# Attention kernel: the softmax shift by four reductions on VectorE, the token queries on ScalarE and GpSimd, one more pair sum on GpSimd

### What is the reference?

```python
# one layer: x is (4, 128, 512), ctx is (4, 2048, 512), 16 heads of 32
def xattn(x, k, v, w_proj, b_proj):
    scores = jnp.einsum('bthd,bshd->bhts', q, k)      # q and k each scaled by 32 ** -0.25
    w = jax.nn.softmax(scores, axis=-1)
    out = jnp.einsum('bhts,bshd->bthd', w, v).reshape(B, T, W)
    return out @ w_proj.T + b_proj
x = x + xattn(layernorm(x), ctx, ctx, w_proj, b_proj)
x = x + gated_scan_block(layernorm(x))                # attn_* weights
x = x + mixture_of_experts(layernorm(x))              # 8 experts, top 2, 2 shared
```

### What was edited?

The negated maxima are written straight into the float16 column of the queries by a first reduction, and once more in float32 by a second. A third reduction, over one element, negates the float16 part again; a fourth adds the two and writes the float16 rest. They replace one reduction, one cast and one subtraction. The two casts and the subtraction of `token_queries` leave VectorE: ScalarE writes both high copies in one instruction, GpSimd subtracts. `PLAIN` is now one step, so GpSimd makes seven pair sums of a group instead of six, and TensorE has one set of direct denominators instead of two. `MAXIMA` gives the pairs 4, 5, 3 and 4 tiles (4, 4, 3 and 5 before). The loop of TensorE is cut into two functions; the order of its calls is the same as before.

```diff
--- before.py
+++ after.py
@@ -149,7 +149,7 @@
     q1 = temp("q1", [KS, 2, HG, P], F16)
     q2 = temp("q2", [KM, 2, HG, P], F16)
     mx = temp("mx", [P, HG, HG], F32)
-    negm = temp("negm", [P, HG], F32)
+    negm = temp("negm", [P, HG, 2], F32)
     rden = temp("rden", [P, P], F32)
     ones = temp("ones", [P, HD], F32)
     for h in reversed(scoped):
@@ -214,7 +214,8 @@
     xn_done = sem("xn_done")
     xb_done = sem("x_plus_b_proj")
     win_done = sem("win_scaled")
-    xs_step = sem("xs_step")
+    xs_hi = sem("queries_high")
+    xs_lo = sem("queries_low")
     qT_ready = sem("queries_transposed")
     q1_done = sem("queries_copied")
     sh_ready = sem("shifted_transposed")
@@ -294,10 +295,10 @@
     stored = sem("stored")
 
 
-    PLAIN = (3, 7)
+    PLAIN = (7,)
     SUMS = [hs for hs in range(HS) if hs not in PLAIN]
     NS, ND = len(SUMS), len(PLAIN)
-    MAXIMA = (range(5, 9), range(9, 13), range(13, MB), range(0, 5))
+    MAXIMA = (range(4, 8), range(8, 13), range(13, MB), range(0, 4))
 
     def sums(n):
 
@@ -313,6 +314,10 @@
     def block_of(k):
         h, k = divmod(k, 2 * HG)
         return k // 2, 2 * h + k % 2
+
+    def queries_of(j):
+        q = xn[:, :, :].rearrange("p b (c n) -> p (b c) n", c=C)[:, j, :].rearrange("p (a d) -> p a d", a=HG)
+        return q, xs[:, j % 2, :, :]
 
     def maxima_in(i, p):
         j = i + 1 + p // 3
@@ -451,6 +456,14 @@
             act.activation(q2[:, j % 2, :, :], half_bank(6 + j % 2)[0:KM, 512:1024]
                            .rearrange("k (a t) -> k a t", a=HG), ACT.Copy).then_inc(q2_done, 1)
 
+        def queries_high(j):
+            q, z = queries_of(j)
+            act.wait_ge(xn_done, j // C + 1)
+            if j >= 2:
+                act.wait_ge(sh_ready, j - 1)
+            act.activation(z[:, :, 0:2 * HD].rearrange("p a (r d) -> p a r d", r=2),
+                           q.unsqueeze(2).broadcast_to([P, HG, 2, HD]), ACT.Copy).then_inc(xs_hi, 1)
+
         def exponent(n):
             act.wait_ge(st_done, n + 1)
             if n >= 4:
@@ -467,6 +480,8 @@
             split_keys(0, h)
         act.wait_ge(eps_set, 2)
         root(ln1_var, 1, 0, 1)
+        queries_high(0)
+        queries_high(1)
         for h in range(2):
             split_keys(1, h)
         root(ln1_var, B, 1, B)
@@ -477,6 +492,7 @@
         take_shifted(0)
         exponent(0)
         exponent(1)
+        queries_high(2)
         for i in range(G):
             for p in range(HS // 2):
                 for n in scores_in(i, p):
@@ -487,6 +503,8 @@
                     split_keys(i + 3, p)
                 if p == 2 and i + 1 < G:
                     take_shifted(i + 1)
+                if p == 3 and i + 3 < G:
+                    queries_high(i + 3)
 
         def split_first(m):
             act.wait_ge(w_in[0][m], 16)
@@ -593,11 +611,19 @@
         pool.memset(trih[:, 1, :], 1.0).then_inc(one_set, 1)
         pool.memset(eps[:, 0:1], EPS).then_inc(eps_set, 1)
         pool.memset(eps[:, 1:2], EPS * 1e-8).then_inc(eps_set, 1)
+        def queries_low(j):
+            q, z = queries_of(j)
+            pool.wait_ge(xs_hi, j + 1)
+            pool.tensor_tensor(z[:, :, 2 * HD:KS], q, z[:, :, 0:HD], ALU.subtract).then_inc(xs_lo, 1)
+
         for a in range(2, HG):
             split_keys(0, a)
+        queries_low(0)
+        queries_low(1)
         for j in range(1, 3):
             for a in range(HG):
                 split_keys(j, a)
+        queries_low(2)
 
         def pair_sum(n):
             pool.wait_ge(exp_done, n + 1)
@@ -619,6 +645,8 @@
                 if hs in (3, 5) and i + 3 < G:
                     for a in range(hs - 3, hs - 1):
                         split_keys(i + 3, a)
+                if hs == HS - 1 and i + 3 < G:
+                    queries_low(i + 3)
         add_bias()
         pool.wait_ge(xb_done, B)
         pool.memset(zero[:, :], 0.0).then_inc(zero_set, 1)
@@ -681,16 +709,6 @@
             link(dve.bn_stats(st6[:, b, :], src[:, b, :]))
             dve.bn_aggr(mv[:, b, :], st6[:, b, :]).then_inc(done, 1)
 
-        def token_queries(j):
-            q = xn[:, :, :].rearrange("p b (c n) -> p (b c) n", c=C)[:, j, :].rearrange("p (a d) -> p a d", a=HG)
-            z = xs[:, j % 2, :, :]
-            if j >= 2:
-                dve.wait_ge(sh_ready, j - 1)
-            dve.tensor_copy(z[:, :, 0:HD], q).then_inc(xs_step, 1)
-            dve.tensor_copy(z[:, :, HD:2 * HD], q).then_inc(xs_step, 1)
-            dve.wait_ge(xs_step, 3 * j + 1)
-            dve.tensor_tensor(z[:, :, 2 * HD:KS], q, z[:, :, 0:HD], ALU.subtract).then_inc(xs_step, 1)
-
         def take_max(j, k):
             a, q = block_of(k)
             dve.wait_ge(m_ready, MB * j + k + 1)
@@ -698,13 +716,14 @@
 
         def shift(j):
             dve.wait_ge(m_taken, MB * (j + 1))
-            dve.tensor_reduce(negm[:, :], mx[:, :, :], AX.X, ALU.max, negate=True).then_inc(mx_step, 1)
-            dve.wait_ge(mx_step, 3 * j + 1)
             z = xs[:, j % 2, :, :]
-            dve.tensor_copy(z[:, :, KS:KS + 1], negm[:, :].unsqueeze(2)).then_inc(mx_step, 1)
-            dve.wait_ge(mx_step, 3 * j + 2)
-            dve.tensor_tensor(z[:, :, KS + 1:KM], negm[:, :].unsqueeze(2), z[:, :, KS:KS + 1], ALU.subtract)\
-                .then_inc(mx_step, 1)
+            dve.tensor_reduce(z[:, :, KS:KS + 1], mx[:, :, :], AX.X, ALU.max, negate=True).then_inc(mx_step, 1)
+            dve.tensor_reduce(negm[:, :, 0:1], mx[:, :, :], AX.X, ALU.max, negate=True).then_inc(mx_step, 1)
+            dve.wait_ge(mx_step, 4 * j + 1)
+            dve.tensor_reduce(negm[:, :, 1:2], z[:, :, KS:KS + 1], AX.X, ALU.max, negate=True).then_inc(mx_step, 1)
+            dve.wait_ge(mx_step, 4 * j + 3)
+            with nc.allow_low_precision(reason="the sum of two terms is exact and rounded once"):
+                dve.tensor_reduce(z[:, :, KS + 1:KM], negm[:, :, :], AX.X, ALU.add).then_inc(mx_step, 1)
 
         def invert(i):
             dve.wait_ge(den_done, NS * (i + 1))
@@ -735,8 +754,6 @@
         dve.wait_ge(roots, 1)
         first_normed(0, 1)
         dve.wait_ge(xn_done, 1)
-        token_queries(0)
-        token_queries(1)
         dve.wait_ge(x_in, 16)
         first_norm(1, B)
         for k in range(MB):
@@ -744,7 +761,6 @@
         shift(0)
         for j, k in maxima_in(-1, 3):
             take_max(j, k)
-        token_queries(2)
         dve.wait_ge(roots, 2)
         first_normed(1, B)
         dve.wait_ge(xn_done, B)
@@ -766,8 +782,6 @@
                     divide(i - 1)
                 if p == 2 and i + 1 < G:
                     shift(i + 1)
-                if p == 3 and i + 3 < G:
-                    token_queries(i + 3)
         invert(G - 1)
         divide(G - 1)
 
@@ -955,7 +969,7 @@
     @blk.tensor
     def _(pe):
         def queries(j):
-            pe.wait_ge(xs_step, 3 * j + 3)
+            pe.wait_ge(xs_lo, j + 1)
             if j >= 3:
                 pe.wait_ge(o_free, j - 2)
             for a in range(HG):
@@ -975,7 +989,7 @@
                       start=True, stop=True).then_inc(m_ready, 1)
 
         def shifted(j):
-            pe.wait_ge(mx_step, 3 * j + 3)
+            pe.wait_ge(mx_step, 4 * j + 4)
             pe.wait_ge(q1_done, min(j + 2, G))
             for a in range(HG):
                 mm = pe.transpose(half_bank(6 + j % 2)[0:KM, 512 + a * P:512 + (a + 1) * P], xs[:, j % 2, a, :],
@@ -1034,34 +1048,39 @@
         for k in range(MB):
             max_scores(0, k)
         shifted(0)
-        for i in range(-1, G):
-            for p in range(HS // 2):
-                if i < 0 and p < 3:
-                    continue
-                tenants = maxima_in(i, p)
-                for j, k in tenants[0:2]:
+        def first_products(i, p):
+            tenants = maxima_in(i, p)
+            for j, k in tenants[0:2]:
+                max_scores(j, k)
+            for a, n in enumerate(scores_in(i, p)):
+                scores(n)
+                if p == 1 and a == 0 and i + 2 < G:
+                    queries(i + 2)
+                for j, k in tenants[2 + a:3 + a]:
                     max_scores(j, k)
-                for a, n in enumerate(scores_in(i, p)):
-                    scores(n)
-                    if p == 1 and a == 0 and i + 2 < G:
-                        queries(i + 2)
-                    for j, k in tenants[2 + a:3 + a]:
-                        max_scores(j, k)
-                for j, k in tenants[4:]:
-                    max_scores(j, k)
-                if i < 0:
-                    continue
-                done = [HS * i + 2 * p, HS * i + 2 * p + 1]
-                for n in (done[0] - 2, done[1] - 2):
-                    if n >= 0 and not is_plain(n):
-                        denominators(n)
-                for n in done:
-                    values(n)
-                for n in done:
-                    if is_plain(n):
-                        direct_denominators(n)
-                if p == 2 and i + 1 < G:
```

(24 more changed lines are left out.)

### Where does the old version spend its time?

The page is one execution under the profiler, slowest core; times in us unless marked ns, Lnnn a source line. Parts: engine busy times, 40 slices in busy tenths (PEclk is TensorE's granted clock), DMA queues, the critical chain, the costliest instruction groups (busy, mean ns, idle before and its releaser), DMA issues.

```text
span 575.6 us, 16203 instructions
## 1 busy us (share of the span) xinstructions
PE 484.5 (84%) x6987; PEld 339.7 (59%) x6987; DVE 445.1 (77%) x635; ACT 327.4 (57%) x344; POOL 254.1 (44%) x230
## 2 busy tenths in 40 slices
PE   0468988889888898888998984879799999999993
PEld 0025666657666666665666561734488888887641
DVE  3576888888888888888872489888359999999416
ACT  3245655667556666557556253555349888888310
POOL 2356656777567676576546550456101110110050
PEclk9999989999899999899999996798899999999998
DMA  8696877677877778656599513239748999998143
GB/s 257 124 297 204 241 231 200 170 211 221 240 208 187 186 216 254 203 116 180 144 324 403 219 62 146 74 128 412 279 151 304 421 418 417 415 419 352 38 130 109
DMA packets 48252, 133.98 MB, mean 233 GB/s; under 512 B 6450, under 2 KB 31282, under 8 KB 37426
## 3 DMA queue, kind: packets, MB, share of 16 engines
q1 hardware_dynamic: 44500, 120.88, 64.7%
q0 software_dynamic: 3680, 12.06, 5.8%
HBM read 96.74 MB, written 11.01 MB: 187 GB/s over the span
## 4 chain that ended last, share of the span: by engine, by line
DVE 46%; PE 31%; issue 8%; DMA 8%; POOL 4%; ACT 2%; SPq 1%; DVEq 0%; ACTq 0%
DVE mx L697 17%; DVE ws L776 8%; PE bank L974 4%; PE bank L1009 4%; DMA kt<-in_keysT 4%; PE bank L994 3%; POOL xs_rows L651 3%; DVE xs L706 3%; PE bank L1018 3%; PE bank L1074 2%; DVE xs L690 2%; DVE rden L714 2%; DMA wst<-in_ffw 2%; DVE xs L704 2%; PE bank L1026 2%
## 5 line engine op out<-in xcount | busy, mean ns | idle before, releaser
L697 DVE TENSOR_REDUCE mx<-bank 128x1 f32<-128x512 f32 x256 | 163.3, 684 | 50.3 <-PE bank L974 49.2
L462 ACT ACTIVATE pt<-bank 128x1024 f32<-128x1024 f32 x128 | 128.2, 1023 | 81.7 <-PE bank L994 80.1
L606 POOL TENSOR_TENSOR ps<-pt 128x512 f32<-128x512 f32 x96 | 121.2, 1275 | 85.0 <-ACT pt L462 83.9
L776 DVE SCALAR_TENSOR_TENSOR ws<-wst,ws 128x2048 f16<-128x2048 f32 x51 | 116.5, 2301 | 2.3 <-ACT ws L501 2.1
L974 PE MATMUL bank<-kstk,q 96*128 96x512 f16 x256 | 95.0, 413 | 21.3 <-DVE mx L697 9.2
L501 ACT ACTIVATE ws<-wst 128x2048 f16<-128x2048 f32 x48 | 90.5, 1904 | 9.8 <-PE bank L1214 6.6
L587 POOL TENSOR_TENSOR kl<-kt,kh 128x512 f16<-128x512 f32 x62 | 70.5, 1160 | 40.3 <-ACT kh L432 40.3
L994 PEld LDWEIGHTS bank<-q,kstk 98*128 98x128 f16 x1024 | 69.0, 100 | 32.5 <-ACT q L451 12.9
L994 PE MATMUL bank<-q,kstk 98*128 98x128 f16 x1024 | 81.2, 225 | 5.5 <-ACT q L451 4.9
L1146 PE MATMUL bank<-xt,ws 128*128 128x128 f16 x480 | 81.2, 219 | 0.1
L1148 PE MATMUL bank<-xt,ws 128*128 128x128 f16 x480 | 81.2, 219 | 0.0
(11 more groups left out here) (163 smaller groups left out, 706.1 us busy)
## 6 DMA issues: line engine op xcount, KB each, us to landing
wst<-in_ffw SPq DMA_DIRECT2D x51, 1024.0 KB, 10.3
kt<-in_keysT SPq DMA_DIRECT2D x16, 1024.0 KB, 5.4
kstk<-kh SPq DMA_DIRECT2D x128, 128.0 KB, 3.1
v<-in_vals SPq DMA_DIRECT2D x16, 1024.0 KB, 6.5
kstk<-kl SPq DMA_DIRECT2D x64, 128.0 KB, 2.8
xs_rows<-biases SPq DMA_DIRECT2D x15, 256.0 KB, 3.1
x_tok<-xs_rows POOLq DMA_DIRECT2D x15, 256.0 KB, 8.6
ys_rows<-xn POOLq DMA_DIRECT2D x15, 256.0 KB, 6.9
```

The lines of the kernel that those rows point to most:

```text
L462: act.activation(pt[:, n % 4, :, :, :].rearrange("p j a t -> p (j a t)"), bank[:, 2 * (n % 2):2 * (n % 2) + 2, :].rearrange("p j n -> p (j ...
L606: pool.tensor_tensor(ps2[:, sums(n) % 4, :, :], pt[:, n % 4, 0, :, :], pt[:, n % 4, 1, :, :], ALU.add)\
L697: dve.tensor_reduce(mx[:, a, q:q + 1], bank[:, 4 + k % 2, :], AX.X, ALU.max).then_inc(m_taken, 1)
L776: dve.scalar_tensor_tensor(ws[:, home_of(q), 1, m, :, :].rearrange("p c n -> p (c n)"), wst[:, q % 2, m, :, :].rearrange("p c n -> p (c n) ...
```

### How long did it take before?

| | |
|---|---|
| time, median of 3 runs | 576.8 us (575.64 to 578.02) |
| profiled execution: time, span | 577.4 us, 575.6 us |
| busy: TensorE, VectorE, ScalarE, GpSimd | 484.5, 445.1, 327.4, 254.1 us |
| mean granted TensorE clock | 0.966 |
| stretch of 190 to 215 us: TensorE, VectorE, ScalarE, GpSimd busy | 22.38, 20.97, 17.16, 18.61 of 25 us |
| the reciprocals of two groups in a row start at | 136.11 and 154.75 us |

### What did the forecast say?

The prediction took TensorE as nearly full in the attention, 22.38 of 25 us. Its terms, 1.38 + 0.28 + 0.2 = 1.86 us for 15 groups, 28 us less 2, gave 26 us saved: 551 us, between 543 and 563 (8 in 10).

### Did it help?

The edit saved 4.4% of the run time.

The changed kernel takes 551.28 us (median of 4 runs, 549.51 to 553.85) against 577.4 us (4 runs) before: a ratio of 0.9556, 95% interval 0.951 to 0.9601. The profiled execution took 551.84 us, its span is 550.0 us.

What follows compares the result with a forecast made beforehand.

Steps and rivals of the forecast that it cites:

- The shift on the path: Transposes on TensorE wait 1.38 us a group for the shift; four reductions, 0.8 us with gaps, take nearly all away.
- The cause of the slowness: The shift's cast (885 ns) and subtraction (1042 ns) on VectorE look like a wait for GpSimd, whose additions last 1275 ns.
- VectorE's queries: Queries taken off VectorE, about 1.9 us a group, only end the backlog behind TensorE's wait for maxima: 0.28 us each.
- The pair sum: One set of direct denominators on TensorE, 0.62 us, becomes one of summed denominators, 0.42 us: 0.2 us a group.
- The total: Over 15 groups, 1.86 us each makes 28 us; less 2 us for replacement waits, 26 us.
- the reserve: 2 us taken off for waits replacing the old ones: the shifted queries' copy and key copies through the DMA queues.
- The way to the other side: GpSimd, with later sums, holds back exponents and key splits, costing 0.5 us a group net, 584 us; slower 0.03.

### Why was the prediction right?

The forecast was 551 us, between 543 and 563 us; 551.28 us was measured. The main cause of the gain: two tiny VectorE instructions on the path, a cast and a subtraction of four elements a partition that turn the maxima into the shift, waited in the steady groups for a running GpSimd instruction; TensorE waited for them 1.46 us in each undisturbed group. The reductions that replace them, tensor_reduce instructions, don't wait for GpSimd. With that replacement alone the kernel took 557.05 us against 576.16 us.

**The shift on the path.** The prediction read that TensorE waits 1.38 us a group for the shift, and expected four reductions of 170 ns to take it all away. Measured: the four end within 0.59 us (the prediction had added them up to 0.8 us, which changed nothing), the wait is gone from the list, and an undisturbed group with this change alone takes 16.01 us instead of 17.53, 1.52 us less. The step was right. The average of 1.38 us had hidden that an undisturbed group waits 1.46 us and the last ones less.

**The cause of the slowness.** The prediction argued from the likeness of durations that the cast and the subtraction wait for GpSimd; this is now shown. In the trace of before each slow one ends 0.02 to 0.05 us after a GpSimd instruction. With the pair sums near the shift taken off GpSimd and given to TensorE, the unchanged subtraction took 0.18 us in place of 1.19, and the time fell from 576.16 to 567.8 us although TensorE got 0.73 us a group more to do. The Trainium skill, page "SBUF — State Buffer", section "Who interferes with whom", states that VectorE and GpSimd share one pair of ports under an exclusive lock held for a whole instruction, that casts in a two-port mode, and operations with two SBUF inputs against a reading GpSimd, contend for it, and that tensor_reduce never does on trn2. What this case can show agrees: in the kernel before the cast lasts up to 0.96 us and the subtraction up to 1.19 us, each 0.18 us where GpSimd is idle, and the reductions stay at 0.16 to 0.18 us while GpSimd works on two key splits in a row, 2.28 us. The ports themselves, and the mode that the cast ran in, no trace here shows.

**VectorE's queries.** Taking the casts and the subtraction that split the queries off VectorE was priced at the backlog of maxima that they cause, 0.28 us a group, not at the 1.9 us that they last. Moved alone, they gave 0.20 us a group (17.53 to 17.33) and 3.3 us in all. The step was right in kind and a little large.

**The pair sum.** One more step whose denominators GpSimd prepares was priced at 0.62 - 0.42 = 0.2 us of TensorE. On top of the other two parts it gives, with the new split of the maxima, 0.20 us a group (15.80 to 15.60). The whole run gained more, 556.62 to 551.28 us, and 3.3 us of that lie before the first reciprocal.

What the prediction did not see is that this part also moves GpSimd's instructions in time. With the old shift put back into the changed kernel, the other parts took 14.6 us off, not the 6 us expected. There the cast and the subtraction waited for two GpSimd instructions that ended sooner, and TensorE waited 0.78 instead of 1.46 us in most groups, but 2.21 us in four of twelve; this makes 2.7 us less in the twelve. Another 3.5 us lie before the first reciprocal, and about 2 us in fewer clock dips of the profiled execution. So the parts don't add up one by one: alone, the shift gives 19.1 us and the other parts 14.6 us; together they give 26 us. The overlap is 7.6 us. By the traces, and as an estimate, it is made up of that 2.7 us, of the late key copies, which cost 6.3 us with all parts together, 2.4 us with the shift alone and nothing with the other parts alone, and of some 1 us at the start.

**The total.** The terms came to 1.86 us a group and an undisturbed group gained 1.93 us. But that the sum of 28 us less 2 us for new waits came out within 1 us is in part luck. The new wait was named rightly (key copies through the DMA queue), and cost 6.3 us, in seven groups, three times the reserve; with the value loads left out after the second group these waits were gone and the kernel took 545.46 us. The sum also counted 15 equal groups, and the last three intervals gained 2.5 us together instead of 5.6. This was made up: the first reciprocal comes 3.9 us earlier, which was not in the sum, and in the profiled executions clock dips cost three groups of before 1.1 us each and one group of after 1.6 us (19.00 - 15.60 - 1.77). The prediction also called 18.6 us the time of a steady group; that was one with a clock dip, an undisturbed one takes 17.53 us. No term of the sum hung on it.

**The way to the other side** was that GpSimd, with more to do, would hold exponents and key splits back. It did not. Its busy time in a group rose from about 12.0 to 13.2 us of 15.60, the exponents waited for a pair sum 1.4 us in all, and no wait ahead of the key copies ended with GpSimd.

### What carries over to other kernels?

A tiny VectorE instruction that lasts about as long as an instruction of GpSimd may be a wait, not work: compare the end times of the two, and if they agree each time, use an operation that doesn't meet GpSimd (here tensor_reduce), before thinking of moving load. Price load taken off an engine by the wait behind it that ends, not by its own duration: here instructions of 1.9 us a group on VectorE were worth 0.2 us. When the groups of a loop become shorter, look at the transfers with the least slack, since the same bytes now have to land in less time.

### What did the runs show of the hardware?

A VectorE instruction that waits for GpSimd doesn't always get into the gap between two GpSimd instructions. With the old shift, a cast and a subtraction of four elements a partition, put back into the changed kernel, the cast took 0.28 to 0.52 us in eight of twelve groups, and in four 2.85 or 2.86 us, until the third GpSimd instruction in a row had ended (101.76 to 104.62 us, with GpSimd at work from 101.07 to 104.58).

The key copies go from SBUF to SBUF in pieces of 128 KB through the same queue as the 1 MB loads. In the four groups of 15.60 us up to 221.70 us, without a late landing, the DMA share was 0.76 to 0.87; in the late ones it was 0.87 to 0.92, but for that with the clock dip (0.78). Without the value loads it was 0.65 to 0.69 in three stretches of 16 us, and no copy was late. The mean share alone doesn't tell the late groups from the others. The loads in flight do better in the cases looked at: with the 1 MB loads of keys and values issued 2.8 and 2.2 us before the copies (104.89, 105.53 and 107.69 us) these landed after 6.5 to 7.3 us, with the loads 4.8 and 2.4 us before them (200.53, 202.91 and 205.31 us) after 4.2 to 5.0 us, and without a value load after 2.5 to 2.7 us.
